# Two attentions on one core: weighing ahead of the fourth head, and the causal maxima's diagonal blocks in units of their own

## What was changed

In the first attention the order of TensorE's queue is written out by group: the scores of a key tile's four heads, a product of the next group's maxima behind each, and the weighing of the key tile before ahead of the fourth head, where it stood behind it. In both attentions the last group has a second copy of its queries and keys in the other half of TensorE's rows, and its heads are taken from the two in turn. In the second attention a query tile's maxima no longer include its diagonal block. The diagonal blocks of four heads and two query tiles make one unit of 8 x 128 columns, which the masks open (two products of four blocks each, twice); its maxima go to `row_max`, those of the keys before to `rest_max`, and VectorE joins the two by an elementwise maximum once a half is complete. The turning of the maxima comes one unit later in the ring.

```diff
         def units_of(c):
             out = []
             for qt in range(c * CT, (c + 1) * CT):
-                width = (qt + 1) * P if causal else S
+                if causal and qt % 2 == 0:
+                    out.append(("diagonal", qt))
+                width = width_of(qt)          # qt * P if causal else S
                 n = 1 if width > CH else min(GH, 2 * heads_a_bank(width))
-                out += [(qt, h, n) for h in range(0, GH, n)]
+                out += [("max", qt, h, n) for h in range(0, GH, n) if width]
...
+            def diagonal_maximum(g, number, qt):
+                c, t = divmod(qt, CT)
+                dve.wait_ge(ring_full, number + 1)
+                nc.vector.tensor_reduce(row_max[g % 2][:, c, :, t:t + 2].rearrange("p h t -> p t h"),
+                                        ring[number % 2][:].rearrange("p b (n w) -> p b n w", w=P), AX.X, ALU.max).then_inc(ring_free, 1)
+
+            def join(g, c):
+                dve.wait_ge(ring_free, turn_after[g, c])
+                nc.vector.tensor_tensor(row_max[g % 2][:, c, :, :], row_max[g % 2][:, c, :, :], rest_max[g % 2][:, c, :, :], ALU.max).then_inc(joined, 1)
...
             def score(g, number, qt, h, heads):
...
-                        if filled and i % in_bank == 0:
-                            mask(ps[:, bank, :].rearrange("p (n w) -> p n w", n=in_bank), base, 0, True)
                         last = nc.tensor.matmul(ps[:, bank, at:at + hi - lo], q[rows, qt // CT, h + i, qt % CT * P:(qt % CT + 1) * P], k[rows, h + i, lo:hi],
-                                                start=not filled, stop=i % in_bank == in_bank - 1 if filled else not added)
-                        if added:
-                            last = mask(ps[:, bank, at + hi - lo - P:at + hi - lo].unsqueeze(1), base, 0, False)
+                                                start=True, stop=True)
                 last.then_inc(ring_full, 1)
 
+            def diagonal(g, number, qt):
+                q, k, base = pair_of(g)
+                rows, ps = slice(base, base + SROWS), ring[number % 2]
+                for j in range(2):
+                    block = slice((qt + j) * P, (qt + j + 1) * P)
+                    of = slice(block.start % CH, block.start % CH + P)
+                    for h in range(GH):
+                        yield P
...
+                        if h == 0:
+                            mask(ps[:, j, :].rearrange("p (n w) -> p n w", w=P), base, 0, True)
+                        last = nc.tensor.matmul(ps[:, j, h * P:(h + 1) * P], q[rows, qt // CT, h, of], k[rows, h, block], start=False, stop=h == GH - 1)
+                last.then_inc(ring_full, 1)
...
             def keys_by_queries(g, c, kt):
...
+                    q, k, base = last_copy if on_both(g, heads) and h >= GH // 2 else pair_of(g)
...
-            def side_by_side(one, other):
...
+            def causal_tile(g, c, kt, here, before):
+                heads, maxima, had = begin(keys_by_queries(g, c, kt)), begin(ring_work(g + 1, (g, c), here)), [0, 0]
+                while heads[1] is not None or maxima[1] is not None:
+                    n = 0 if maxima[1] is None or (heads[1] is not None and had[0] <= had[1]) else 1
+                    products = (heads, maxima)[n]
+                    had[n] += products[1]
+                    make_next(products)
+                if first_q(kt, c) == CH // 2:
+                    return before + [(g, c, kt)]
+                for step in before:
+                    weigh(*step)
+                return [(g, c, kt)]
+
+            def whole_group(g, before):
...
+                for c in range(HALVES):
+                    for kt, here in zip(key_tiles(c), ring_of(g, c)):
+                        heads = begin(keys_by_queries(g, c, kt))
+                        for h in range(GH):
+                            if h == GH - 1:
+                                for step in before:
+                                    weigh(*step)
+                            make_next(heads)
+                            if c or kt or h:
+                                make_maximum()
+                        before = [(g, c, kt)]
...
-            for g, c in halves:
-                for kt, here in zip(key_tiles(c), ring_of(g, c)):
-                    side_by_side(keys_by_queries(g, c, kt), ring_work(g + 1, (g, c), here))
-                    if not (causal and first_q(kt, c) == CH // 2):
-                        for step in behind_by:
-                            weigh(*step)
-                        behind_by = []
-                    behind_by.append((g, c, kt))
+            for g in range(GROUPS):
+                if causal:
+                    for c in range(HALVES):
+                        for kt, here in zip(key_tiles(c), ring_of(g, c)):
+                            to_weigh = causal_tile(g, c, kt, here, to_weigh)
+                else:
+                    to_weigh = whole_group(g, to_weigh)
```

More of the change, by code:

```diff
@@ L66 @@
 MASKED = -1e30
+LOWEST = -3.0e38
 class Program:
@@ L223, in load_part @@
 def load_part(p, sp, layer, g, q, k, j):
-    s = g % SLOTS
-    base, rows = s % 2 * HALF, slice(g * GD, (g + 1) * GD)
+    s, of = g % SLOTS, min(g, GROUPS - 1)
+    base, rows = s % 2 * HALF, slice(of * GD, (of + 1) * GD)
     to = slice(base + j * HD, base + (j + 1) * HD)
@@ L576, in attention @@
         probs = [sb(f"p{j}", [P, GH, CH]) for j in range(2)]
+        rest_max = [sb(f"restmax{j}", [P, HALVES, GH, CT]) for j in range(2)] if causal else None
         row_max, neg_max, o_sb, rden, o_out = p.row_max, p.neg_max, p.o_sb, p.rden, p.o_out
@@ L594, in pair_of, with on_both @@
             return qs[s // 2], ks[s // 2], s % 2 * HALF
+        last_copy = pair_of(GROUPS)
+        assert last_copy[2] != pair_of(GROUPS - 1)[2]
+        def on_both(g, heads):
+            return g == GROUPS - 1 and heads == 1
         def heads_a_bank(width):
@@ L614, in pieces_of, with width_of @@
                 n = heads_a_bank(CH - lo)
-                out += [(kt, h, n, lo, CH) for h in range(0, GH, n)]
-            return out
+                rest = [(kt, h, n, lo, CH) for h in range(0, GH, n)]
+                out += [rest[h] for h in (0, 2, 1, 3)] if on_both(g, n) else rest
+            return out
+        def width_of(qt):
+            return qt * P if causal else S
         def units_of(c):
@@ L621, in units_of, with area_of @@
             for qt in range(c * CT, (c + 1) * CT):
-                width = (qt + 1) * P if causal else S
+                if causal and qt % 2 == 0:
+                    out.append(("diagonal", qt))
+                width = width_of(qt)
                 n = 1 if width > CH else min(GH, 2 * heads_a_bank(width))
-                out += [(qt, h, n) for h in range(0, GH, n)]
+                out += [("max", qt, h, n) for h in range(0, GH, n) if width]
             return out
+        def area_of(unit):
+            return 2 * GH * P if unit[0] == "diagonal" else unit[3] * width_of(unit[1])
         def ring_of(g, c):
@@ L635, in ring_of @@
             columns = [GH * (CH - first_q(kt, c)) for kt in tiles]
-            area = [n * min((qt + 1) * P if causal else S, S) for qt, h, n in units]
+            area = [area_of(unit) for unit in units]
             out, done, u = [], 0, 0
@@ L652, in attention @@
         halves = [(g, c) for g in range(GROUPS) for c in range(HALVES)]
-        first_ring = [("max", *u) for u in units_of(0)] + [("max", *u) for u in units_of(1)]
-        first_ring.insert(len(units_of(0)) + 1, ("turn", 0, 0))
+        first_ring = units_of(0) + units_of(1)
+        first_ring.insert(len(units_of(0)) + 2, ("turn", 0, 0))
         ring_number, ring_end, turn_after = {}, {}, {}
@@ L673, in attention @@
                 step_number[g, c, kt] = len(step_number)
-                for piece in pieces_of(kt, c):
+                for piece in pieces_of(g, kt, c):
                     piece_number[g, c, piece] = len(piece_number)
@@ L683, in place_max @@
             def place_max(g, c):
-                q, _, base = pair_of(g)
                 where = (-1, ("turn", g, c)) if (-1, ("turn", g, c)) in ring_number else ((g - 1, 1) if c == 0 else (g, 0), ("turn", g, c))
                 sp.wait_ge(ring_free, ring_number[where] + 1)
-                for j in range(2):
-                    sp.dma_start(q[base + SROWS + j:base + SROWS + j + 1, c, :, :].bitcast(F32).rearrange("o h (t q) -> o (h t) q", q=P),
-                                 neg_max[c][:, j, :].bitcast(F32)).then_inc(neg_in[c], 16)
+                for q, _, base in [pair_of(g)] + ([last_copy] if g == GROUPS - 1 else []):
+                    for j in range(2):
+                        sp.dma_start(q[base + SROWS + j:base + SROWS + j + 1, c, :, :].bitcast(F32).rearrange("o h (t q) -> o (h t) q", q=P),
+                                     neg_max[c][:, j, :].bitcast(F32)).then_inc(neg_in[c], 16)
             def store(g, c):
@@ L796, in take @@
                     maximum(g, number, *rest)
```

(100 more changed lines are left out.)

24 lines of the change are left out of this document (11 added, 13 removed).

## What the kernel has to compute

```python
def _L0_attn_ref(x, ...):                       # first layer: every query sees every key
    ...
    attn = jnp.einsum('bhqd,bhkd->bhqk', q, k) * scaling
    probs = jax.nn.softmax(attn, axis=-1)
    out = jnp.einsum('bhqk,bhkd->bhqd', probs, v)
...
def _attention(x, Wq, Wk, Wv, Wo):              # second layer: causal
    ...
    scores = jnp.einsum('bqhd,bkhd->bhqk', q, k) / np.sqrt(HD).astype(np.float32)
    scores = jnp.where(causal, scores, jnp.finfo(scores.dtype).min)
    probs = jax.nn.softmax(scores, axis=-1)
    out = jnp.einsum('bhqk,bkhd->bqhd', probs, v).reshape(b, s, d)
...
x = x + _layernorm(_L0_attn_ref(_layernorm(x, axis=-1), ...), axis=-1)
x = x + _layernorm(_L0_ffn_ref(_layernorm(x, axis=-1), ...), axis=-1)
```

## The kernel as it stood

| engine | busy, us | share of the span | instructions |
|---|---|---|---|
| TensorE, products (PE) | 1817.4 | 90% | 11960 |
| TensorE, weight loads (PEld) | 1042.6 | 51% | 11960 |
| VectorE (DVE) | 1352.1 | 67% | 1826 |
| ScalarE (ACT) | 1095.8 | 54% | 2066 |
| GpSimd (POOL) | 301.2 | 15% | 246 |

### Its profile

How to read it: one execution, slowest core, us unless ns; L and a number is a source line. 1 busy time by engine, 2 the same in 40 slices (tenths; PEclk the granted TensorE clock), 3 DMA queues, 4 the chain that set the end, 5 groups by cost and what they waited for, 6 DMA issues and landing times.

```text
span 2025.6 us, 31440 instructions
## 1 busy us (share of the span) xinstructions
PE 1817.4 (90%) x11960; PEld 1042.6 (51%) x11960; DVE 1352.1 (67%) x1826; ACT 1095.8 (54%) x2066; POOL 301.2 (15%) x246
## 2 busy tenths in 40 slices
PE   6989888888888888887888999999999997999998
PEld 5863333333333333333554555555555545888886
DVE  6878888888888888852665677777777721333333
ACT  3321777777777777774332266666666653333332
POOL 5433000000000000001111264000000001434433
PEclk9995999999999999999899599999999977999999
DMA  6595343334333343001679747474655101112110
GB/s 235 208 276 79 43 60 50 48 48 71 48 48 48 48 56 54 17 7 26 208 244 308 122 91 106 57 109 63 81 69 76 31 9 45 42 42 83 41 42 22
DMA packets 174874, 170.21 MB, mean 84 GB/s; under 512 B 79660, under 2 KB 132284, under 8 KB 172700
## 3 DMA queue, kind: packets, MB, share of 16 engines
q1 hardware_dynamic: 171164, 160.87, 39.6%
q0 software_dynamic: 1648, 5.13, 0.9%
q10 hardware_dynamic: 1936, 2.50, 0.4%
HBM read 95.71 MB, written 71.30 MB: 82 GB/s over the span
## 4 chain that ended last, share of the span: by engine, by line
PE 50%; issue 25%; DVE 9%; ACT 7%; DMA 4%; POOL 4%; ACTq 0%; SPq 0%; POOLq 0%; DVEq 0%
PE a_o_ps L894 13%; PE a_s L869 11%; ACT a_p L740 6%; DVE rmax L770 5%; PE g_down_ps L1720 4%; PE g_up_ps L1681 4%; PE g_gate_ps L1681 4%; PE r_pair_ps L533 3%; PE a_ring L847 2%; PE f_row_ps L1292 2%; PE r_v_ps L520 1%; DMA g_whole<-in_w_gate 1%; PE a_ring L882 1%; PE f_unit_ps L1318 1%; PE g_t_ps L1690 1%
## 5 line engine op out<-in xcount | busy, mean ns | idle before, releaser
L770 DVE TENSOR_REDUCE rmax<-a_ring 128x1 f32<-128x1024 f32 (+6 forms) x864 | 957.6, 1142 | 247.2 <-PE a_ring L818 127.0
L740 ACT ACTIVATE a_p<-a_s 128x512 f32<-128x512 f32 (+1 forms) x1632 | 843.4, 594 | 397.7 <-PE a_s L869 363.7
L894 PE MATMUL a_o_ps<-a_p,v 128*32 128x512 f32 (+3 forms) x3584 | 440.4, 571 | 0.0
L847 PE MATMUL a_ring<-k,q 62*128 62x512 f32 (+3 forms) x896 | 350.0, 469 | 31.9 <-DVE rmax L770 30.2
L869 PE MATMUL a_s<-a_q,a_k 64*128 64x512 f32 (+1 forms) x1088 | 324.4, 396 | 29.3 <-ACT a_p L740 29.3
L869 PE MATMUL a_s<-q,k 64*128 64x512 f32 (+1 forms) x1088 | 322.8, 394 | 29.6 <-ACT a_p L740 27.9
L847 PE MATMUL a_ring<-a_k,a_q 62*128 62x512 f32 (+3 forms) x896 | 323.3, 435 | 25.4 <-DVE rmax L770 23.8
L869 PEld LDWEIGHTS a_s<-a_q,a_k 64*128 64x128 f32 x1088 | 171.2, 193 | 215.8 <-ACT a_p L740 162.7
L869 PEld LDWEIGHTS a_s<-q,k 64*128 64x128 f32 x1088 | 169.0, 189 | 208.6 <-ACT a_p L740 155.7
L847 PEld LDWEIGHTS a_ring<-k,q 62*128 62x128 f32 x896 | 159.4, 204 | 64.6 <-DVE rmax L770 61.4
L847 PEld LDWEIGHTS a_ring<-a_k,a_q 62*128 62x128 f32 x896 | 145.9, 184 | 36.9 <-DVE rmax L770 34.4
(11 more groups left out here) (177 smaller groups left out, 2312.9 us busy)
## 6 DMA issues: line engine op xcount, KB each, us to landing
v<-v_scr SPq DMA_DIRECT2D x64, 256.0 KB, 12.7
q<-q_scr SPq DMA_DIRECT2D x96, 128.0 KB, 7.2
k<-k_scr SPq DMA_DIRECT2D x48, 256.0 KB, 9.1
a_q<-q_scr SPq DMA_DIRECT2D x96, 128.0 KB, 7.3
a_k<-k_scr SPq DMA_DIRECT2D x48, 256.0 KB, 9.3
v_scr<-r_v SPq DMA_DIRECT2D x8, 1024.0 KB, 4.6
q_scr<-r_parts SPq DMA_DIRECT2D x16, 512.0 KB, 4.8
k_scr<-r_parts SPq DMA_DIRECT2D x16, 512.0 KB, 3.5
```

What stands on the lines that cost most here:

```text
L740: nc.scalar.activation(probs[j % 2][:, h:h + heads, lo:hi], s_ps[n % SB][:, 0:heads * (hi - lo)].rearrange("p (n w) -> p n w", n=heads), A ...
L770: nc.vector.tensor_reduce(out, scores, AX.X, ALU.max).then_inc(ring_free, 1)
L847: last = nc.tensor.matmul(ps[:, bank, at:at + hi - lo], q[rows, qt // CT, h + i, qt % CT * P:(qt % CT + 1) * P], k[rows, h + i, lo:hi], st ...
L894: last = nc.tensor.matmul(o_ps[h * VW:(h + 1) * VW, lo:CH], va[g % VSETS][:, kt, h, :], probs[j % 2][:, h, lo:CH], start=kt == 0, stop=kt ...
```

## Timing with the edit

The kernel now needs 4.4% more time.

The changed kernel takes 2115.08 us (median of 4 runs, 2109.88 to 2123.08) against 2026.84 us for the kernel before on the same chip: a ratio of 1.0439, 95% interval 1.0401 to 1.0476. It is slower; the forecast was 1944 us. The profiled execution took 2119.27 us, its span 2117.4 us, and TensorE's mean granted clock is 0.925 where it was 0.956. All ratios compare fast executions, and all profiles read here are of fast ones but that of the run in which the turn comes one unit earlier (2125.21 us).

A forecast was written before the change was run, and what follows sets the result against it. It took a loop through three engines (2.66 us a key tile) to bound the first attention, VectorE next, and nearly full TensorE the second: 2026 - 66 - 6 - 10 = 1944 us, range 1908 to 1985.

The forecast's parts named there:

- The columns to stream are the same by count, ... so only the starts of some 290 fewer products are saved, and the masks' delay ahead of VectorE.: Second attention, maxima: 24,576 columns a group as before, some 290 fewer product starts; 10 us saved, between 35 saved and 20 lost.
- 10 us saved: Second attention: gain from fewer product starts and the masks' delay ahead of VectorE, between 35 us saved and 20 lost.
- the forecast's slower case: First attention saves only 20 us, small diagonal products cost the second 50 us: 2056 us; chance of slower 0.05.
- so the 1.00 us runs beside the exponentials: First attention: weighing ahead of the fourth head, three scored banks with ScalarE, hides its 1.00 us; 66 us saved.
- a gain of 66 us: First attention: groups fall from 46.9 to 42.5 us with VectorE setting the pace, 15 groups x 4.4 us.
- The chain: First attention: loop of exponential, fourth head's score, weighing, next tile's first score; about 2.66 us a key tile with issue.
- 6 us: First attention's last group, with no maxima to pair with: gain of some 6 us from the second copy.
- the saving of mask work itself: Second attention: 896 mask products over 128-key blocks, 193 us of overlapping busy time, go; wider mask products replace them.
- the count of the columns: Second attention: columns to stream for the maxima stay the same, 24,576 a group.

## Looking back

### Why the prediction was wrong

**The main cause.** The forecast was 1944 us; the kernel took 2115.08 us, where the kernel before takes 2026.84. In the second attention the diagonal blocks of four heads and two query tiles became one unit of the two-slot ring through which TensorE hands its scores to VectorE, and the two engines wait for each other around it. With the maxima put back as they were and all else of the change kept, the kernel took 2010.49 us. TensorE fills such a unit for some 1.7 us (1278.63 to 1280.30), during which VectorE stands idle 1.74 us; VectorE then reads it for 1.23 us, and TensorE stands 0.92 us at the next product that wants its slot, with the weighing of the values behind it in the queue. A group of four heads so takes 36.2 us at full clock instead of 32.78, and 3.0 of these 3.4 us are TensorE standing idle (5.1 us a group, where it was 2.1). Over the 14 groups from the second to the fifteenth, which took 458.6 us before and 555.2 after, that is 14 x 3.4 = 48 us of the 96.6 us lost. That the fill lies on the path shows with the masks of each unit (the products that add -1e30 to the scores of keys that a query must not see) issued twice: 0.65 us more of product time a unit made the key tiles with such a unit 0.65 us longer each, where it could be read at full clock. With units of one query tile the 36.2 us fell to 35.1 us; of the other 2.3 us, 1.8 are TensorE's idle time as well, and what lengthened those waits was not tried.

**The clock is the other half.** Behind the waits the granted clock fell to 1.2 GHz, about once in a group, for 6.8 to 13.7 us at a time: 133 us in the 14 groups, where the kernel before stood at 2.4 GHz all the while, and with the maxima put back it fell for 6.8 us. The rest of the 96.6 us, some 49 us, is that. It is a cost of its own: with one score product in each half of the queries issued five times where TensorE waits for the turn of the maxima, the clock stood at half for 55 us, groups without a fall took 36.21 us, one with a fall of 3.41 us 37.75 us, and the whole went from 2115 to 2082 us though TensorE did more. The Trainium skill, "TensorE: Matmul & The Clock Gate", section "A second HAM failure mode: psum-queue depth-cycling", tells of a kernel whose clock oscillated because TensorE went idle for short times between groups of products as it cycled through PSUM banks; the trace agrees: the waits ahead of the falls, 0.90 us up to 1467.35 and 0.97 us up to 1495.37, are waits for a ring slot. The forecast had no term for the clock.

**The step that failed in the second attention: "The columns to stream are the same by count, ... so only the starts of some 290 fewer products are saved, and the masks' delay ahead of VectorE."** The count was right and the conclusion wrong. Before, the masks' columns were spread over units of which VectorE could read one while TensorE filled the other: VectorE was reading for 55% of the time that the masks took. Gathered into four units a group, it was 6%, and nearly all of them stand between VectorE and its next work. 10 us saved were forecast; the diagonal units cost 105 us. A sum of TensorE's work says nothing where two engines pass buffers to and fro; the time to fill one slot had to be set against the time to read the other.

**"The small diagonal products cost the second 50 us in a stage that TensorE fills", the forecast's slower case.** It had the right stage and sign and a wrong reason: with the diagonal block's columns split off into products of their own inside the old units, 24 more a group, a group took 33.06 us instead of 32.78.

**The step that failed in the first attention: "so the 1.00 us runs beside the exponentials", a gain of 66 us.** It gained 10.5 us (its last output was copied at 938.5 us, now at 928.0), the last group's 1.4 us among them. The weighing, 1.00 us of TensorE, was moved in front of the fourth head on the ground that three scored banks would keep ScalarE busy. But four heads are scored between one weighing and the next, and there are three banks: the last of the four needs the bank of the first, so it can't be scored before that head's exponential has ended, and that head is scored only behind the weighing. This holds wherever among the heads the weighing stands. The chain of waits after has the same four links as before (start, us, what):

```profile
573.00 0.61 ACT a_p L760
573.61 0.04 issue
573.65 0.50 PE a_s L923
574.16 0.99 PE a_o_ps L950 x8
575.15 0.44 PE a_s L923
575.60 0.02 issue
575.62 0.61 ACT a_p L760
```

Exponential, score, weighing, score: 2.62 us, where it was 2.67 us. The names of the heads have moved, the loop hasn't. The key tiles that carry a turn or a division, some 3.74 us each, stayed as they were. The chain was rightly read; the new order wasn't walked through with the banks counted.

**The last group** of the first attention, whose heads alternate between two copies, went from 42.11 to 40.75 us: 1.4 us, where 6 us were forecast for it without a working. No run here takes the copy alone out.

**What held** was the saving of mask work itself (203.5 to 91.8 us of busy time for all masks of the maxima) and the count of the columns; neither sets the time here.

### What to carry to other kernels

In a ring of two slots, weigh every unit by two times, how long its producer fills it and how long its reader reads it; here gathering work into one big unit with a long fill made the two engines take turns, though the sum of the work shrank. Whatever waits for a slot holds up what stands behind it in the queue: the weighing at 1282.12 us, whose exponentials had ended at 1278.28, stood behind a ring product's wait of 0.92 us. The Trainium skill, "PSUM — Partial Sum Buffer", section "Engine vs sequencer instructions", says that TensorE's products start and complete in program order; the trace agrees, as the weighing was ready through all of that wait. And before an order of issue is called better, walk one period of the loop with the buffers counted: if the step that was moved still lies between the same two uses of a buffer, the loop is as long as before.

### What was not expected of the hardware

In the changed kernel every fall of TensorE's clock between 1200 and 1600 us followed a wait of 0.89 to 0.97 us ahead of the turn of the maxima, with TensorE working on both sides of it. The length of that one wait does not decide alone: with units of one query tile four of the five falls followed a wait of 0.58 us, and the kernel before kept full clock in the 14 groups through waits of up to 0.76 us. A fall of 3.41 us cost 1.54 us of time, in the kernel with repeated products and in that with units of one query tile alike. More work on TensorE doesn't always hold the clock: score products repeated inside the wait cut the time at half clock from 133 to 55 us, while masks issued twice, with TensorE's waits as long as before, raised it to 212 us. Which property of the work decides stays open.

The last group of the second attention, which has no maxima to make, ran almost wholly at half clock before the change (43.04 us, 40.96 of it at half) and after it (43.34 us, 42.36). In the kernel with the masks twice it happened to run at full clock, in 27.05 us. Before the change, then with the masks twice:

```profile
1642.00:1684.00 42.00, 41.78 (x177) 19.31 (x175) 1.36 (x4) 18.10 (x35) 0.00 (x0) 0.51 0.03 7
...
1810.00:1840.00 30.00, 25.42 (x191) 12.84 (x191) 2.05 (x6) 18.45 (x36) 0.00 (x0) 0.99 0.04 11
```

So some 16 us of the kernel's time hang on the clock of its last group alone.
